# Projections of two attentions as three products of rounded parts, with softmax sums moved to ScalarE, in a two-layer cross-attention and mixture-of-experts kernel

### Which function is being tuned?

```python
def reference(x, ctx, mask, g_xattn, g_ffn, ...):
    # stage 1: 8 heads of 64; keys are the 120 context rows and the 512 rows themselves
    lat = _layernorm(x)
    q = ln(lat) @ Wq.T
    k, v = split(concat([ln(ctx) @ Wkv.T, ln(lat) @ Wlkv.T], axis=1))
    attn = softmax(where(mask, rmsnorm(q) * SCALE @ rmsnorm(k).T, -max))
    x = x + tanh(g_xattn[0]) * ((attn @ v) @ Wo.T + bo)
    # stage 2: 8 experts, 2 per token, gelu(x @ w1[e]) @ w2[e], weighted
    x = x + tanh(g_ffn[0]) * experts0(x)
    # stage 3: 16 heads of 32; keys are the 120 context rows
    q = _layernorm(x) @ wq + bq
    attn = softmax(q @ (ctx @ wk + bk).T / sqrt(32))
    x = x + tanh(g_xattn[1]) * ((attn @ (ctx @ wv + bv)) @ wo + bo)
    # stage 4: router (top 2 of 8) and gated experts (silu(x @ w1) * (x @ w3)) @ w2
    return x + tanh(g_ffn[1]) * experts1(_layernorm(x))
```

### What does the change do?

In both attentions the output projection, and in the second also the projection of queries, becomes three accumulated products of a high part (rounded to `float32r`) and a low part (the rest, rounded): high by high, high by low, low by high. ScalarE writes the high part of an input as it empties the bank, VectorE writes the low part from the same bank, and the bank is free after that. The weights are split once, by ScalarE and VectorE. In the second softmax VectorE keeps only the maximum and the reciprocal: subtraction and sum go to ScalarE, which takes the exponential of each of the 8 heads of a step apart, with the head's negated maximum as bias and the sum as an accumulator, and reads the scores from PSUM itself. The scale goes into the queries. To make room, the values of the second attention come in a ring of three sequences, some buffers are shared, and the scratch for descriptors of dynamic DMA is set to 2048.

```diff
 # attention0, TensorE: the output projection
+                        pe.wait_ge(w_low, 4)
                         for c in range(DC):
-                            mm = nc.tensor.matmul(m, OT[:, c, t * P:t * P + P], wo[:, c, :],
-                                                  start=(c == 0), stop=(c == DC - 1))
+                            for i, (o, w) in enumerate(((OTh, wo_h), (OTh, wo_l), (OTl, wo_h))):
+                                mm = nc.tensor.matmul(m, o[:, c, t * P:t * P + P], w[:, c, :], start=(c == 0 and i == 0),
+                                                      stop=(c == DC - 1 and i == 2))
 # ScalarE, then VectorE: the attended values
-                        i = act.activation(OT[:, t, :], m, ACT.Copy)
+                        act.activation(OTh[:, t, :], m, ACT.Copy).then_inc(o_high, 1)
+                        return
...
+                def values_low(b, f):
+                    t = f[1]
+                    bk, n = fill(b, f)
+                    dve.wait_ge(o_high, DC * (b - 1 if t == 3 else b) + t + 1)
+                    dve.tensor_tensor(OTl[:, t, :], mb[bk], OTh[:, t, :].bitcast(F32), ALU.subtract).then_inc(emptied[bk], 1)
...
 # attention1, SyncE: the ring of values
+                def load_v(i):
+                    if i >= 3:
+                        wait_filled(sp, i - 3, ("pv", 3))
+                        sp.nop(nofuse=True)
+                    sp.dma_start(V[:, i % 3, :], k.V1[:, ORDER[i], :]).then_inc(v_in[i % 3], 16)
...
 # TensorE: scores, queries, outputs
-                        pe.wait_ge(centred, u - 1)
+                        pe.wait_ge(exp_done, u - 1)
...
-                            mm = nc.tensor.matmul(m, wq[:, c, a * P:a * P + P], xT[:, c, :], start=(c == 0), stop=(c == DC - 1))
+                            for j, (w, x) in enumerate(((wq_h, xh), (wq_h, xl), (wq_l, xh))):
+                                mm = nc.tensor.matmul(m, w[:, c, a * P:a * P + P], x[:, c, :], start=(c == 0 and j == 0),
+                                                      stop=(c == DC - 1 and j == 2))
...
-                            mm = nc.tensor.matmul(m, OT[:, c, a * P:a * P + P], wo[:, c, :], start=(c == 0), stop=(c == DC - 1))
+                            for j, (o, w) in enumerate(((OTh, wo_h), (OTh, wo_l), (OTl, wo_h))):
+                                mm = nc.tensor.matmul(m, o[:, c, a * P:a * P + P], w[:, c, :], start=(c == 0 and j == 0),
+                                                      stop=(c == DC - 1 and j == 2))
 # ScalarE
                 def exp(u):
-                    act.wait_ge(centred, u + 1)
-                    act.activation(Pr[:, u % 3, :, :, :], Pr[:, u % 3, :, :, :], ACT.Exp, scale=DH1 ** -0.5).then_inc(exp_done, 1)
+                    act.wait_ge(max_done, u + 1)
+                    if u >= 3:
+                        act.wait_ge(turned[1], u - 2)
+                    for h in range(2):
+                        for g in range(4):
+                            col = slice(4 * h + g, 4 * h + g + 1)
+                            e = act.activation(Pr[:, u % 3, h, g, :], Sb[u % 2][:, h, g, :], ACT.Exp, bias=nmax[:, u % 3, col],
+                                               accum_out=ssum[:, u % 3, col])
+                    e.then_inc(exp_done, 1)
...
-                        x = act.activation(xT[:, :, a * P:a * P + P], chunks(m), ACT.Copy)
+                        act.activation(xh[:, :, a * P:a * P + P], chunks(m), ACT.Copy).then_inc(x_high, 1)
+                        return
...
+                act.wait_ge(wq_in, 32)
+                act.activation(wq_h[:, :, :], wq_raw, ACT.Copy).then_inc(w_high, 1)
                 for n in bodies:
+                    if n == 0:
+                        act.wait_ge(wo_in, 48)
+                        act.activation(wo_h[:, :, :], wo_raw, ACT.Copy).then_inc(w_high, 1)
 # VectorE
-                def centre(u):
-                    flat8 = smax[:, u % 3, :].rearrange("p (h g) -> p h g", h=2)
+                def greatest(u):
                     dve.wait_ge(s_done, u + 1)
-                    dve.tensor_reduce(flat8, Sb[u % 2], AX.X, ALU.max).then_inc(max_done, 1)
-                    dve.wait_ge(max_done, u + 1)
-                    if u >= 3:
-                        dve.wait_ge(turned[1], u - 2)
-                    dve.tensor_tensor(Pr[:, u % 3, :, :, :], Sb[u % 2], flat8.unsqueeze(3).to_broadcast([P, 2, 4, CL]), ALU.subtract)\
-                        .then_inc(centred, 1)
-
-                def total(u):
+                    dve.tensor_reduce(nmax[:, u % 3, :].rearrange("p (h g) -> p h g", h=2), Sb[u % 2], AX.X, ALU.max, negate=True)\
+                        .then_inc(max_done, 1)
+
+                def inverse(u):
                     dve.wait_ge(exp_done, u + 1)
-                    dve.tensor_reduce(ssum[:, u % 3, :].rearrange("p (h g) -> p h g", h=2), Pr[:, u % 3, :, :, :], AX.X, ALU.add)\
-                        .then_inc(sum_done, 1)
-                    dve.wait_ge(sum_done, u + 1)
                     dve.reciprocal(rinv[:, u % 3, :], ssum[:, u % 3, :]).then_inc(rinv_done, 1)
...
+                def low(n, f):
...
+                    if kind == "yt":
+                        dve.wait_ge(x_high, QT * i + a + 1)
+                        x = dve.tensor_tensor(xl[:, :, a * P:a * P + P], chunks(m), xh[:, :, a * P:a * P + P].bitcast(F32), ALU.subtract)
+                    else:
+                        dve.wait_ge(o_high, DC * i + a + 1)
+                        x = dve.scalar_tensor_tensor(OTl[:, a, :], m, bv[:, a:a + 1], OTh[:, a, :].bitcast(F32), ALU.add, ALU.subtract)
+                    x.then_inc(emptied[bk_], 1)
...
-    nc = bacc.Bacc("TRN2", target_bir_lowering=False, num_devices=1)
+    nc = bacc.Bacc("TRN2", target_bir_lowering=False, num_devices=1, dynamic_dma_scratch_size=2048)
```

More of the change, by code:

```diff
@@ L116 @@
 KV_AT = {1: (10,), 3: (11,), 5: (12,), 7: (13,), 9: (14,), 11: (15,)}
+WO_AT = 10
 HIGH_AT = {4: 0, 6: 1, 8: 2}
@@ L229, in attention0 @@
         sem = lambda n: sems.enter_context(nc.semaphore("a0_" + n))
-        wkv, wo = sb("wkv", [P, CC, 2 * D]), sb("wo", [P, DC, D])
+        wkv = sb("wkv", [P, CC, 2 * D])
+        wo_h = sb("wo_h", [P, DC, D], F32R)
+        wo_raw, wo_l = (v[:, :].rearrange("p (c n) -> p c n", c=DC) for v in two_kinds(nc, ctx, "a0_wo_l", DC * D))
         wh, wl = (w[:, 0:3 * DC * D].rearrange("p (c n) -> p c n", c=DC) for w in (k.wh, k.wl))
@@ L239, in attention0 @@
         veps, rstd = sb("veps", [P, 5]), sb("rstd", [P, 5])
-        xT = sb("xT", [P, DC, P])
-        xh, xl = (v[:, :].rearrange("p (r c n) -> p r c n", r=2, c=DC) for v in (k.xh, k.xl))
+        xC = sb("xC", [P, CC, CL])
+        xh, xl, xT = (v[:, :].rearrange("p (r c n) -> p r c n", r=2, c=DC) for v in (k.xh, k.xl, k.xl_raw))
         qk, qkn = (k.wl_raw[:, (AHEAD + i) * 4 * D:(AHEAD + i + 1) * 4 * D].rearrange("p (r n) -> p r n", r=2) for i in range(2))
@@ L252, in attention0 @@
         nmax, rsum, rinv = sb("nmax", [P, 4]), sb("rsum", [P, 4]), sb("rinv", [P, 4])
-        OT, R = sb("OT", [P, DC, S]), k.R
-        OT_flat, R_flat = OT[:, :, :].rearrange("p c n -> p (c n)"), R[:, :, :].rearrange("p c n -> p (c n)")
+        OT_raw, OT_high = two_kinds(nc, ctx, "a0_OT", DC * S)
+        OTh, OTl, R = OT_high[:, :].rearrange("p (c n) -> p c n", c=DC), sb("OTl", [P, DC, S], F32R), k.R
+        OT_flat, R_flat = OT_raw[:, :], R[:, :, :].rearrange("p c n -> p (c n)")
         wk1, wv1 = (v[:, 0:CC * D].rearrange("p (c n) -> p c n", c=CC) for v in (OT_flat, R_flat))
@@ L290, in attention0 @@
         x0_turn = [bank[:, 0, :], bank[:, 1, :]]
+        o_high = sem("o_high")
         w_high, w_low, xh_ready, xl_ready = sem("w_high"), sem("w_low"), sem("xh_ready"), sem("xl_ready")
@@ L363, in _ @@
                     sp.dma_start(raw[i], ins[src].rearrange("(c p) n -> p c n", p=P)[:, :, c:c + D]).then_inc(raw_w_in[i], 16)
-                for dst, src in ((wkv, "wkvT"), (wo, "woT")):
-                    sp.dma_start(dst[:, :, :], ins[src].rearrange("(c p) n -> p c n", p=P)).then_inc(w_in, 16)
+                for dst, src in ((wkv[:, :, :], "wkvT"), (wo_raw, "woT")):
+                    sp.dma_start(dst, ins[src].rearrange("(c p) n -> p c n", p=P)).then_inc(w_in, 16)
                 sp.dma_start(bog[:, :], ins["bo0"][None, :].to_broadcast([P, D])).then_inc(bias_in, 16)
@@ L580, in do @@
                             for c in range(CC):
-                                mm = nc.tensor.matmul(m[0:rows, :], xT[:, c, 0:rows], wkv[:, c, at:at + D], start=(c == 0), stop=(c == CC - 1))
+                                mm = nc.tensor.matmul(m[0:rows, :], xC[:, c, 0:rows], wkv[:, c, at:at + D], start=(c == 0), stop=(c == CC - 1))
                         else:
@@ L720, in empty @@
                         ch, g_, b_ = (CC, lxg, lxb) if t == QT else (DC, lng, lnb)
-                        if t:
-                            act.wait_ge(xl_ready, QT * (b + 1) + t)
+                        if t == QT:
```

(97 more changed lines are left out.)

4 lines of the change are left out of this document (3 added, 1 removed).

### What does the profiler show before the change?

One profiled execution on the slowest core, in us unless ns is written; L12 is line 12 of the kernel. 1 busy time (PEld: TensorE's weight loads), 2 busy tenths in 40 slices (PEclk: granted clock), 3 DMA queues, 4 the chain that ended last, 5 costly groups with the idle time before them and its releaser, 6 DMA issues. The chain is left out here.

```text
span 3921.0 us, 62693 instructions
## 1 busy us (share of the span) xinstructions
PE 3700.8 (94%) x21884; PEld 2919.8 (74%) x21884; DVE 2895.4 (74%) x4523; ACT 1886.0 (48%) x2671; POOL 1091.0 (28%) x1039
## 2 busy tenths in 40 slices
PE   7899999999899999999979999859999999999998
PEld 4556665566468889889965555559999999999997
DVE  5567766676668778787637887477888788888885
ACT  2556555565446555554425454214444444444443
POOL 2222211222001111111005675233333434333332
PEclk9999999999899999999989999859999999999999
DMA  4000001000248787786641231137777777776774
GB/s 164 29 32 13 30 33 35 27 13 22 81 150 282 246 277 254 254 282 205 207 146 57 76 97 55 43 98 213 236 233 234 234 214 237 236 236 211 235 235 128
DMA packets 387248, 597.05 MB, mean 152 GB/s; under 512 B 26592, under 2 KB 192544, under 8 KB 386849
## 3 DMA queue, kind: packets, MB, share of 16 engines
q1 hardware_dynamic: 352865, 522.21, 39.8%
q0 software_dynamic: 24864, 58.54, 6.8%
q10 hardware_dynamic: 9368, 14.33, 1.0%
HBM read 535.88 MB, written 59.12 MB: 152 GB/s over the span
## 5 line engine op out<-in xcount | busy, mean ns | idle before, releaser
L1488 PE MATMUL bank<-e_xh,e_WH 128*128 128x256 f32 x1984 | 563.5, 284 | 9.5 <-DVE e_xl L1360 5.3
L1329 DVE TENSOR_TENSOR e_all<-e_all_raw,e_WH 128x2048 fp32r<-128x2048 f32 x240 | 545.6, 2289 | 36.3 <-ACT e_WH L1323 36.2
L1488 PE MATMUL bank<-e_xh,e_all 128*128 128x256 f32 x1984 | 562.5, 283 | 0.0
L1488 PE MATMUL bank<-e_xl,e_WH 128*128 128x256 f32 x1984 | 562.4, 283 | 0.0
L1323 ACT ACTIVATE e_WH<-e_all_raw 128x2048 fp32r<-128x2048 f32 x240 | 458.2, 1910 | 184.5 <-DMA e_all_raw<-in_w 184.2
L1541 PE MATMUL bank<-e_WH,e_hh 128*128 128x512 f32 x1192 | 473.5, 397 | 0.0
L1541 PE MATMUL bank<-e_WH,e_hl 128*128 128x512 f32 x1192 | 468.4, 393 | 0.0
L1488 PEld LDWEIGHTS bank<-e_xh,e_WH 128*128 128x128 f32 x1984 | 379.3, 191 | 14.7 <-issue 12.9
L1488 PEld LDWEIGHTS bank<-e_xl,e_WH 128*128 128x128 f32 x1984 | 379.3, 191 | 0.9
L1488 PEld LDWEIGHTS bank<-e_xh,e_all 128*128 128x128 f32 x1984 | 379.4, 191 | 0.0
L1564 ACT ACTIVATE e_sil<-bank 128x256 f32<-128x256 f32 x248 | 95.4, 385 | 366.8 <-PE bank L1488 365.4
(11 more groups left out here) (379 smaller groups left out, 9187.2 us busy)
## 6 DMA issues: line engine op xcount, KB each, us to landing
e_all_raw<-in_w SPq DMA_DIRECT2D x320, 512.0 KB, 4.6
f_wl_raw<-in_w SPq DMA_DIRECT2D x120, 1024.0 KB, 5.7
e_all_raw<-in_w SPq DMA_DIRECT2D x80, 1024.0 KB, 5.4
e_rest_raw<-in_w SPq DMA_DIRECT2D x72, 1024.0 KB, 5.6
f_X<-in_x SPq DMA_DIRECT2D x32, 256.0 KB, 2.6
f_R<-in_x SPq DMA_DIRECT2D x32, 256.0 KB, 4.1
x<-f_R SPq DMA_DIRECT2D x32, 256.0 KB, 2.0
a_X<-x SPq DMA_DIRECT2D x32, 256.0 KB, 4.9
```

The lines of the kernel that those rows point to most:

```text
L1329: dve.tensor_tensor(self.WL(p), self.raw(p), self.WH(p).bitcast(F32), ALU.subtract).then_inc(self.w_ready.sem, 1)
L1488: mm = nc.tensor.matmul(up[n % RING][:, q * ROWS:q * ROWS + ROWS], w, xx[:, c, :], start=(c == 0 and i == 0), stop=(c == DC - 1 and i == 2))
```

### How long did it take before?

| | |
|---|---|
| time, median of 3 runs | 3915.5 us (3915.26 to 3916.49) |
| the profiled execution | 3922.73 us, span 3921.0 us |
| mean granted TensorE clock | 0.973 of full speed |
| busy share of the span | TensorE 94%, weight loads 74%, VectorE 74%, ScalarE 48%, GpSimd 28% |
| stage 1, the first attention | about 0 to 1050 us |
| stage 3, the second attention | about 2030 to 2520 us |

### What was predicted before the run?

TensorE was taken to bound both attentions; savings of 22 us in the first and 13 us in the second, whose step falls only to about 6.9 us, sum to 35 us: 3880 us, range 3838 to 3932.

### Faster or slower?

Slower: a run takes 1.0% more time than it did.

The changed kernel takes 3960.2 us (median; 3955.9 to 3965.0) against 3916.0 us (median of four runs): a ratio of 1.0105, 95% interval 1.0093 to 1.0117. It is slower by about 41 us. The profiled execution took 3964.99 us, span 3963.2 us.

The account below looks back on a forecast made before the run.

Parts of the forecast that it names:

- priced VectorE by its load: Second attention: VectorE loses 2.3 us a step, which was not the limit; in the first, new subtractions fit beside 68% busy.
- An exponential with its read: Second softmax: 0.37 + 0.2 us, less overlap, 0.45 us each; eight make 3.6 us a step, ScalarE some 6.2 us.
- the strongest way to slower: Second attention: exponential with read takes 0.57 us, ScalarE at 7.1 sets 7.8 us steps; 45 us lost, 22 won, 3938 us.
- The saving on TensorE: Both attentions: each product saves about 0.19 us; 128 products give 24 us in the first, 256 give 49 us in the second.
- That TensorE bounds the second attention: TensorE is busy 96% of a window of the second attention, so it sets the time there.
- The first attention: 128 products there save 24 us, of which 22 us were kept; VectorE's new subtractions fit beside 68% busy.

### Why was the prediction wrong?

It forecast 3880 us, 35 us faster; the kernel takes 3960 us, 41 us slower by the ratio (1.0105).

**The main cause.** In the second attention a PSUM bank of turned rows or attended values used to be free when ScalarE had copied it. Now ScalarE writes the high part, then VectorE the low part, and only then TensorE may fill the bank again; both engines come to it in the order of their programs. With the low parts left out there, and TensorE's products as many as in the changed kernel, the time fell by 0.0126 of that of the kernel before, 49 us, to 0.9979 (0.9969 to 0.9989) of it. With the low parts, TensorE waited up to 2.8 us at a time for them, 28.1 of 373 us in all for those of the attended values.

**The step that failed.** The prediction priced VectorE by its load: it loses 2.3 us a step, so its new subtractions were not priced at all in the second attention. The load did fall (212 instead of 301 of 373 us), yet VectorE's subtraction became what TensorE waits for: a bank filled soon after 2286.0 us was free only when VectorE had come to it at 2290.3 us. Two hand-overs in a row, on two banks, were the price, and a busy share doesn't show it. In that step VectorE was even idle for 2.70 us before, waiting for a root from GpSimd, and the work behind that wait stood ahead of the subtraction. Moving this row work behind the low parts, in two of the eight steps of a body, only moved the wait: TensorE's waits for the low parts of the attended values fell from 28.1 to 21.4 us, but the ratio stayed at 1.0088 (1.0071 to 1.0105), 7 us less and not clear of noise, since the work then delayed the maximum of the next step and the banks behind its exponentials.

**The clock.** The prediction left TensorE's clock out. After these waits it ran at the lower level: 0.50, or 1.2 GHz, over 6.5 us that followed 6 us with only 2.11 us of work; the mean of the middle stretch fell from 0.99 to 0.91. With 24 products whose results nobody reads put into the waits of each body (one sequence, eight steps) the clock stayed at 0.97 there and 22 us came back (ratio 1.0049), about half of the loss. The Trainium skill, in "TensorE: Matmul & The Clock Gate", section "HAM oscillation — how this bites in real kernels", describes a kernel whose matmuls wait between short bursts and start each one at the lower clock; the trace here agrees, with 0.50 after the waits.

**ScalarE.** An exponential with its read was put at 0.45 us, and ScalarE at 6.2 us a step, as full as TensorE. Measured is 0.34 us from start to start (2205.94 to 2206.28), 2.7 us a step, and ScalarE is busy 250 of 373 us. So the strongest way to slower, ScalarE full at 7.1 us a step and 3938 us, named the right side for a reason that does not hold; that the time came out on that side was luck. The exponentials do cost something where a bank waits behind them: without low parts the kernel with them takes 0.9979 and without them 0.9929, 20 us apart. With plain products they make the 64 steps 23.9 us longer (456.1 instead of 432.2 us): TensorE waits up to 2.7 us for the fourth bank of values behind them, and runs at half clock after that. Beside the low parts, however, moving them back made the kernel slower (1.0136 against 1.0105), because VectorE then reaches the low parts later: TensorE's waits for those of the attended values rose from 28.1 to 37.2 us.

**The saving on TensorE.** A product was said to save 0.19 us. From start to start a rounded product of 512 columns takes 0.23 us, so three take 0.70 us instead of 0.86 us and a product saves 0.16 us: 20 us in the first attention and 41 us in the second, not 24 and 49 us. The Trainium skill gives 215.7 ns for back-to-back matmuls of 512 columns at the full clock ("TensorE: Matmul & The Clock Gate", section "Wait — 56ns, not 53.3ns?"); the 233 ns measured here for rounded float32 decide.

**That TensorE bounds the second attention** was true (363 of 373 us) but narrow. VectorE was at 45.8 of 50 us in the window that was read. With neither low parts nor exponentials by head only about 28 us were gained in all, 11.5 of them in the 64 steps (420.7 instead of 432.2 us). A middle body stayed at 57.8 us (58.1 before), and TensorE's longest waits were for VectorE's residual, 17.7 of 373 us. So of the 41 us most did not come even without the two additions.

**The first attention** was to bring 22 us and brought 4.4 us. By the trace alone (no run took it apart, and the change there also gave the turned rows a second buffer), counted from exponential to exponential, the three steps with most of the output projections are shorter by 2.6 us a body together. But the steps 5, 9 and 13, in which values are emptied by two engines, are each longer by about 0.6 us; the step after 5 gives 0.6 us back. In four of the eight bodies steps 10 and 11 are together longer by 1.1 us, with the clock at half for 3.4 us.

What stays open: no run kept the low parts and gave TensorE its bank back earlier. So it isn't shown how the 49 us divide between the wait for VectorE's turn and its subtraction itself, about 0.7 us a bank.

### What carries over to other kernels?

Price a hand-over of a buffer, not only the engines' load: when a second engine must touch a bank before it is free, add the time from "full" to the moment when that engine's program comes to it, and ask what the producer does meanwhile. That program can itself be waiting for a third engine, as here for a root from GpSimd. When TensorE is dense, also price its clock after each new wait of some microseconds: here that was about half of the loss. And before taking work from a bound engine, read how near the next one is: VectorE, busy 92% of a window, left little of a cut of 41 in 432 us.

### What did the runs show of the hardware?

- More work for TensorE in its waits made the kernel faster: 24 unread products a body brought 22 us, with the granted clock at 0.97 instead of 0.91 in the middle of the second attention.
- An exponential of 120 elements with an accumulator (0.37 us) and its read (0.22 us) follow each other every 0.34 us, since they overlap; 0.57 us, the sum of single durations, overstates it.
